# Query, key and maxima parts copied from SBUF to SBUF, and identity products where TensorE is idle

## The edit

The parts of q and k are copied from `parts` straight into the stacks, six copies as soon as either is split, with no store in between; so are the three parts of the maxima. For this the columns of wq and wk are reordered once by ScalarE, so that a partition of `parts` is (dimension, head). ScalarE may write `parts` again when the copies have landed. The sa and ca columns are computed directly by 16 small products. TensorE multiplies the identity by itself into a spare bank: 10 times ahead of `c_ready`, 3 times after the first `h_cols`, 12 times ahead of the first fill. Constants move between and within engines, and the loads of the first expert's weights and the stores of the null rows move from unit 1 to unit 3.

```diff
-    "constants": (None, None, None, (-0.539, 0.064)),
-    "ones": (None, None, None, (0.164, 1.16)),
+    "constants": (None, None, None, (-0.5, -0.5)),
...
+        wqk_rows = z_all[0][:, 0:2 * DK * D].rearrange("p (w j n) -> p w j n", w=2, j=DK)
...
-                sp.dma_start(wqk_sb[:, n], w.rearrange("(j p) n -> p j n", p=P)).then_inc(attn_w_loaded, 16)
+                sp.dma_start(wqk_rows[:, n], w.rearrange("(j p) n -> p j n", p=P)).then_inc(qk_loaded, 16)
...
-                    sp.dma_start(mod_dram[:, :], mod_rows[:, 0:5 * D]).then_inc(mod_stored, 16)
+                    sp.dma_start(mod_dram[:, :], mod_rows[:, 2 * D:5 * D]).then_inc(mod_stored, 16)
...
                     sp.wait_ge(low_ready, 2 * u + w + 1)
-                    sp.dma_start(split_dram[u, w], parts[w]).then_inc(parts_stored[w], 16)
-                    if w == 1:
-
-                        for v in range(2):
-                            sp.wait_ge(parts_stored[v], 16 * (u + 1))
-                            if u >= STACKS:
-
-                                sp.wait_ge(st_filled, 2 * SLOTS * (u - STACKS + 1))
-                            stack = (q_stack, k_stack)[v][u % STACKS]
-                            for g in range(NTERMS):
-                                part = (Q_PART, K_PART)[v][g]
-                                src = split_dram[u, v, :, part, :].rearrange("(h d) t -> d h t", d=HD)
-                                sp.dma_start(stack[g * HD:(g + 1) * HD, :, :], src).then_inc(stack_loaded[u % STACKS], 16)
-                    if early < EARLY and u == 1 and w == 1:
+                    if u >= STACKS:
+
+                        sp.wait_ge(st_filled, 2 * SLOTS * (u - STACKS + 1))
+                    stack = (q_stack, k_stack)[w][u % STACKS]
+                    for g in range(NTERMS):
+                        part = (Q_PART, K_PART)[w][g]
+                        sp.dma_start(stack[g * HD:(g + 1) * HD, :, :], parts[w][:, part, :]).then_inc(stack_loaded[w][u % STACKS], 16)
+                    if early < EARLY and u == 3 and w == 1:
                         load_weights(early, first_w_loaded)
                         early += 1
+                        sp.wait_ge(pool_const, NULL_MADE)
+                        sp.dma_start(routed_dram[NULL_ROW:NULL_ROW + P, :], null_rows[:, :]).then_inc(null_stored, 16)
+                        sp.dma_start(sum_dram[N:N + P, :], null_rows[:, 0:D]).then_inc(x1_stored, 16)
...
-                    sp.dma_start(max_dram[u], max_parts[:, :, :]).then_inc(max_stored, 16)
-                    sp.wait_ge(max_stored, 16 * (u + 1))
-                    sp.dma_start(q_stack[u % STACKS][KS:KB, :, :],
-                                 max_dram[u].rearrange("h a t -> a h t")).then_inc(max_loaded[u % STACKS], 16)
+                    for a in range(3):
+                        sp.dma_start(q_stack[u % STACKS][KS + a:KS + a + 1, :, :],
+                                     max_parts[:, a, :]).then_inc(max_loaded[u % STACKS], 16)
...
+            act.wait_ge(qk_loaded, 32)
+            for n in range(2):
+                act.activation(wqk_sb[:, n].rearrange("p j (a d h) -> p (j a) d h", a=2, d=HD),
+                               wqk_rows[:, n].rearrange("p j (a h d) -> p (j a) d h", a=2, d=HD),
+                               ACT.Copy).then_inc(qk_turned, 1)
...
                     if u >= 1:
-                        act.wait_ge(parts_stored[w], 16 * u)
+                        act.wait_ge(stack_loaded[w][(u - 1) % STACKS], 16 * NTERMS * stack_turn(u - 1))
...
                     if u >= 1:
-                        act.wait_ge(max_stored, 16 * u)
+                        act.wait_ge(max_loaded[(u - 1) % STACKS], 16 * 3 * stack_turn(u - 1))
...
+            def keep_busy(count):
+
+                for _ in range(count):
+                    pe.matmul(st[2][:, :], identb[:, :], identb[:, :].unsqueeze(1).to_broadcast([P, 4, P]),
+                              start=True, stop=True)
+
...
+            pe.wait_ge(pool_const, IDENT_MADE + 1)
+            keep_busy(10)
             pe.wait_ge(c_ready, 1)
...
-            modulation(0)
-
-            pe.wait_ge(setup_dve, 3)
+            pe.wait_ge(wmod_loaded[0], 16)
             for m in range(4):
-                ins = pe.transpose(misc2[0][:, m * B:(m + 1) * B], mod_rows[:, m * P:(m + 1) * P], ident[0:B, 0:B])
+                for j in range(DK):
+                    ins = pe.matmul(mx[0][:, m * B:(m + 1) * B], wmod_sb[:, j, m * P:(m + 1) * P], c_silu[:, j, :],
+                                    start=(m == 0 and j == 0), stop=(m == 3 and j == DK - 1), skip_group_check=True)
             ins.then_inc(setup_mm, 1)
...
+                    if b == 0 and j == DK - 1:
+                        keep_busy(3)
...
                     if n == 0 and u == 0:
+                        keep_busy(12)
                         pe.wait_ge(pool_const, CAUSAL_MADE)
                         pe.wait_ge(mod_ready, 1)
                     if n == 0:
-                        pe.wait_ge(stack_loaded[u % STACKS], 16 * 2 * NTERMS * stack_turn(u))
+                        for v in range(2):
+                            pe.wait_ge(stack_loaded[v][u % STACKS], 16 * NTERMS * stack_turn(u))
...
                     for i in range(TT):
-                        own(dve.bn_stats(stats[:, i, :], xs[:, b * TT + i, :]))
-                        ins = dve.bn_aggr(moments[:, i, :], stats[:, i, :])
-                        if i < TT - 1:
-                            own(ins)
-                    ins.then_inc(stats_ready, 1)
+                        dve.bn_stats(stats[:, i, :], xs[:, b * TT + i, :]).then_inc(stats_ready, 1)
+                    for i in range(TT):
+                        dve.wait_ge(stats_ready, 2 * TT * b + TT + i)
+                        dve.bn_aggr(moments[:, i, :], stats[:, i, :]).then_inc(stats_ready, 1)
...
-                    dve.memset(k_stack[key[1]][96:128, :, :].bitcast(F32), TWO_ONES).then_inc(ones_made, 1)
...
```

More of the change, by code:

```diff
@@ L161, in attention_steps @@
             spread(s, "constants", [("constants", 1)])
-            spread(s, "ones", [("ones", n) for n in range(STACKS)])
         if s == -2:
@@ L217, in sem @@
             return ctx.enter_context(nc.semaphore(name))
-        split_dram = nc.dram_tensor("split_dram", [UNITS, 2, P, 3, T], BF16)
-        max_dram = nc.dram_tensor("max_dram", [UNITS, HU, 3, T], BF16)
-        mod_dram = nc.dram_tensor("mod_dram", [B, 5 * D], F32)
+        mod_dram = nc.dram_tensor("mod_dram", [B, 3 * D], F32)
         gb_dram = nc.dram_tensor("gb_dram", [B, D], F32)
@@ L347, in build @@
         attn_w_loaded = sem("attn_w_loaded")
+        qk_loaded = sem("qk_loaded")
+        qk_turned = sem("qk_turned")
         first_w_loaded = sem("first_w_loaded")
@@ L368, in build @@
         low_ready = sem("low_ready")
-        parts_stored = [sem(f"parts_stored{w}") for w in range(2)]
-        stack_loaded = [sem(f"stack_loaded{i}") for i in range(STACKS)]
+        stack_loaded = [[sem(f"stack_loaded{w}_{i}") for i in range(STACKS)] for w in range(2)]
         mx_filled = sem("mx_filled")
@@ L375, in build @@
         mlow_ready = sem("mlow_ready")
-        max_stored = sem("max_stored")
         max_loaded = [sem(f"max_loaded{i}") for i in range(STACKS)]
@@ L415, in build @@
         STEPS = attention_steps()
-        IDENT_MADE, CAUSAL_MADE, V0_MADE, NULL_MADE, V1_MADE, CONSTS = 2, 4, 5, 6, 7, 15
+        IDENT_MADE, CAUSAL_MADE, V0_MADE, NULL_MADE, CONSTS = 2, 4, 5, 6, 15
         ON_ACT = ("h_cols", "values", "z_cols", "h2_cols", "router")
@@ L492, in _ @@
             for key in STEPS:
[L493 to L496, removed]
                 if key[0] == "weights":
@@ L513, in _ @@
                     sp.dma_start(mods[:, :, :, :].rearrange("p b m d -> p b (m d)"),
-                                 mod_dram[:, 2 * D:5 * D].partition_broadcast(P)).then_inc(mods_loaded, 16)
+                                 mod_dram[:, :].partition_broadcast(P)).then_inc(mods_loaded, 16)
                 if key[0] == "split":
@@ L601, in _ @@
             made(CAUSAL_MADE)
+            own(pool.memset(v_rows[0], 0.0))
+            const(pool.memset(v_rows[0][:, :, :, HD:HD + 1], 1.0))
+            made(V0_MADE)
+            pool.memset(k_stack[0][96:128, :, :].bitcast(F32), TWO_ONES).then_inc(ones_made, 1)
+            pool.wait_ge(ones_made, 1)
             def early_constants():
-                own(pool.memset(v_rows[0], 0.0))
-                const(pool.memset(v_rows[0][:, :, :, HD:HD + 1], 1.0))
-                made(V0_MADE)
+                pool.wait_ge(xn_ready, TT)
                 own(pool.memset(null_rows[:, :], 0.0))
@@ L610, in early_constants @@
                 made(NULL_MADE)
[L612 to L615, removed]
                 own(pool.memset(earlier[:, :], 1.0))
@@ L629, in late_constants @@
                 const(pool.memset(before[:, 0, :], 0.0))
+            def late_constants():
+                pool.wait_ge(low_ready, 2)
```

(38 more changed lines are left out.)

## What the kernel has to compute

```python
mod = (silu(c) @ wmod).reshape(4, 6, 1, 256)         # sa, ca, ga, sb, cb, gb
h = layernorm(x) * (1 + ca) + sa                     # x: 4 x 512 x 256
x = x + ga * attention(h, Wq, Wk, Wv, Wo)            # causal softmax, 16 heads of 16
h = layernorm(x) * (1 + cb) + sb
x = x + gb * moe(h, gate_w, w1, w3, w2)              # 8 experts, F = 512, top 2 of a softmax
```

## The kernel as it stood

| what | value |
|---|---|
| time, median of 3 (range) | 569.39 us (566.31 to 570.6) |
| the profiled execution: its own time, its span | 568.03 us, 566.3 us |
| TensorE busy, share of the span | 497.4 us, 88% |
| VectorE, ScalarE, GpSimd busy | 327.7, 179.4, 220.5 us |
| TensorE busy from 100 to 150 us | 49.24 us |
| row-maximum reductions, VectorE (line 1254) | 176, mean 637 ns |
| load of one stack term, 128 KB | 96, median 6.0 us from issue to landing |
| store of one unit's q or k parts, 384 KB | 16, median 2.3 us from issue to landing |
| mean granted TensorE clock over the span | 0.923 |

### Profiler output for the unedited kernel

The page is one execution under the profiler, slowest core; times in us unless marked ns, Lnnn a source line. Parts: engine busy times, 40 slices in busy tenths (PEclk is TensorE's granted clock), DMA queues, the critical chain, the costliest instruction groups (busy, mean ns, idle before and its releaser), DMA issues.

```text
span 566.3 us, 10081 instructions
## 1 busy us (share of the span) xinstructions
PE 497.4 (88%) x3514; PEld 359.1 (63%) x3514; DVE 327.7 (58%) x738; ACT 179.4 (32%) x374; POOL 220.5 (39%) x235
## 2 busy tenths in 40 slices
PE   3959697999998989989986599799999999999990
PEld 1432353456554655546534488799999999999980
DVE  4358664875889776788256356855444453544420
ACT  1330153765566645755751311010110101011100
POOL 3320010221342265145418604764544445156542
PEclk9985597999999998999996689899999999999995
DMA  8299644724556091929267403754444344635321
GB/s 290 100 160 213 153 109 60 143 34 100 70 116 96 32 188 59 140 75 363 97 230 248 130 21 60 174 93 78 69 74 72 70 75 69 198 62 85 55 39 19
DMA packets 48177, 64.00 MB, mean 113 GB/s; under 512 B 5364, under 2 KB 38332, under 8 KB 48096
## 3 DMA queue, kind: packets, MB, share of 16 engines
q1 hardware_dynamic: 39104, 48.88, 36.4%
q0 software_dynamic: 9024, 14.47, 15.1%
HBM read 44.05 MB, written 21.39 MB: 116 GB/s over the span
## 4 chain that ended last, share of the span: by engine, by line
PE 48%; DMA 21%; issue 10%; DVE 10%; POOL 4%; SPq 3%; ACT 2%; DVEq 0%; POOLq 0%; ACTq 0%
PE mx L854 17%; DMA out<-xs,arena 9%; PE st L864 6%; DMA arena<-split_dram 6%; PE pv L975 5%; PE mx L931 4%; PE st L958 3%; SPq L531 3%; PE misc L910 3%; DMA split_dram<-arena 3%; PE mx L935 2%; PE misc L997 2%; DMA out<-sum_dram 2%; DVE row_max L1254 1%; PE st L962 1%
## 5 line engine op out<-in xcount | busy, mean ns | idle before, releaser
L854 PE MATMUL mx<-arena 128*128 128x128 f32 x1248 | 157.0, 281 | 8.8 <-DVE arena L1158 8.8
L854 PEld LDWEIGHTS mx<-arena 128*128 128x128 f32 x1248 | 152.6, 197 | 12.1 <-DVE arena L1158 10.4
L1254 DVE TENSOR_REDUCE row_max<-mx 128x1 f32<-128x512 f32 (+3 forms) x176 | 108.3, 637 | 42.4 <-PE mx L935 40.6
L776 ACT ACTIVATE arena<-st 128x512 f32<-128x512 f32 (+1 forms) x176 | 92.7, 555 | 55.6 <-PE st L962 53.2
L1164 DVE TENSOR_TENSOR arena<-arena,mx 128x512 f32<-128x512 f32 x39 | 26.8, 687 | 106.9 <-PE mx L854 106.9
L931 PE MATMUL mx<-arena 96*128 96x128 bf16 (+3 forms) x256 | 70.1, 332 | 21.1 <-DMA arena<-split_dram 15.9
L725 ACT ACTIVATE arena<-mx 128x512 f32<-128x512 f32 x39 | 23.3, 597 | 200.7 <-PE mx L854 200.7
L864 PE MATMUL st<-arena 128*128 x312 | 73.9, 380 | 0.9 <-DVE xs L1180 0.9
L650 POOL DMA_INDIRECT sum_dram<-xs,arena x26 | 41.4, 1593 | 75.4 <-DVE xs L1180 74.8
L958 PE MATMUL st<-arena 99*128 99x512 bf16 (+3 forms) x256 | 63.0, 307 | 0.0
L931 PEld LDWEIGHTS mx<-arena 96*128 96x128 bf16 x256 | 22.6, 104 | 63.7 <-DVE row_max L1254 27.5
(11 more groups left out here) (178 smaller groups left out, 537.1 us busy)
## 6 DMA issues: line engine op xcount, KB each, us to landing
arena<-split_dram SPq DMA_DIRECT2D x96, 128.0 KB, 6.0
arena<-w SPq DMA_DIRECT2D x24, 512.0 KB, 8.7
split_dram<-arena SPq DMA_DIRECT2D x16, 384.0 KB, 2.3
arena<-routed_dram SPq DMA_DIRECT2D x39, 129.5 KB, 2.1
xs<-x SPq DMA_DIRECT2D x4, 512.0 KB, 8.8
sum_dram<-xs SPq DMA_DIRECT2D x4, 512.0 KB, 10.1
arena<-wmod SPq DMA_DIRECT2D x3, 512.0 KB, 6.4
mods<-mod_dram SPq DMA_DIRECT2D x1, 1536.0 KB, 8.6
```

What stands on the lines that cost most here:

```text
L776: act.activation(probs[k][:, h0:h0 + nh, :], src, ACT.Exp).then_inc(exp_done, 1)
L854: ins = pe.matmul(bank[:, i * P:(i + 1) * P], up_w[k % 2][:, which, j, i * P:(i + 1) * P], xg_cols[:, j, :], start=(i == 0 and j == 0), st ...
L1254: dve.tensor_reduce(row_max[:, u % 2, i, h0:h0 + nh], mx[f % 2][:, 0:nh * w].rearrange("p (h s) -> p h s", h=nh), AX_X, ALU.max).then_inc( ...
```

## Timing with the edit

The kernel now needs 7.4% more time.

The changed kernel takes 610.93 us (median of 4, 606.21 to 614.05) against 568.12 us (median of 4, 566.31 to 570.6): ratio 1.0743, 95% interval 1.0644 to 1.0843, so it is slower by 7%. The profiled execution took 613.93 us, with a span of 612.2 us.

The account below looks back on a forecast made before the run. TensorE was taken to set the pace from about 100 us, waiting for data before, with start shifts carrying through to the end. Four gains, 18.5 us, less 2.5 us for ScalarE's hold gave net 16 us: 553 us, range 543 to 565 us.

Parts of the forecast that it names:

- the 5.5 us: Unit 0's start: gain from having no store and issuing q's six copies as soon as q is split, some 5.5 us.
- 2.5 us in all: Cost set against the gains: ScalarE waits for the copies of the parts to land before writing the next unit's parts and exponentials.
- the 6.5 us: ScalarE, held until the copies into the stack land, was to wait up to 6.5 us longer.
- the other side: Slower case: ScalarE loses, say, 4 us at each of seven later units, 28 us against 18.5, ending near 579 us; slower 0.06.
- the 18.5 us of the sum: Four gains together: unit 0's earlier start, its fills 2 us, unit 1's copies 4 us, unit 2's store and wait 3 us.
- The first projections: Unit 0's start: projections taking 6.23 us would run at the later pace of 3.60 us, gaining 2.6 us.
- The first fill: Unit 0's first maxima fill, at 41.02 us before, would start near 31.5 us after the first gain.
- the 2 us that were forecast: Unit 0's fills at clock 0.50: TensorE kept awake leaves VectorE's 22 reductions as limit, 14 us for 16.3.
- TensorE's 98% "from about 100 us on": Whole kernel: TensorE sets the pace from about 100 us on, busy 98% of the time, and waits for data before.

## Looking back

### Why the prediction was wrong

Forecast was 553 us, 16 us faster; measured was 610.93 us, 42.8 us slower. The main cause is one that the prediction did not have: the order of the one DMA queue. The six copies of the q of units 3, 5 and 7 may start only when a stack is free, and they now stand in the queue ahead of the maxima of the unit that is scored next. The first of these maxima were ready at 100.9 us and issued at 108.50 us, and TensorE, which needs them for its next scores, stood still for 9.0 us. This came three times, 27.4 us in all, and behind the three waits TensorE worked at a granted clock of 0.50 for 4.5, 16.0 and 8.0 us. With nothing changed but the maxima put ahead of those copies, the time fell from 610.93 to 571.72 us, by 39.2 us. And the kernel before, still over DRAM, showed the same three waits, 26.3 us, once its q loads were put at that place in the queue; it took 613.97 us where 565.39 us were measured beside it, though waits for its stores to land are in that too. The main cost therefore lies not in the copy from SBUF to SBUF but in the place of its wait.

The step that failed: the prediction took it as a gain alone, some 5.5 us, that the store is gone and q's six copies are issued as soon as q is split; it put the wait that moves with them at nothing. For units 0 to 2 there is no such wait, since their stacks are free. From unit 3 on "as soon as" means "as soon as a stack is free", and everything behind in the queue waits as well. The queue's rows of the kernel before showed it, and were not read for this: q's store, the maxima's store and load, k's store, and only then the twelve loads that need the stack. The store to DRAM, which looked like pure detour, was also what let q leave its buffer and the maxima pass.

Even where no stack is waited for, the 5.5 us were not there. From the queue's first DMA for unit 0 until its stack had landed took 15.2 us in the changed kernel and 15.8 us in the kernel before, a gain of 0.6 us: the store went, but issuing a copy took a median of 0.61 us where a load took 0.43, and there are twelve of them.

The held buffers were seen but priced too low. The prediction gave 2.5 us in all to ScalarE's wait until the copies of the parts have landed. A second pair of buffers, which takes that wait away, brought 17.4 us to the changed kernel (593.49 us) and 16.6 us to the one with the maxima ahead (555.17 us). ScalarE's waits were 39.5 us in eight pieces of up to 5.7 us, near the 6.5 us that the prediction named as the most for one. What was wrong was the trust that nearly all of it would be hidden. VectorE subtracts what ScalarE writes, and its next row maxima stand behind that, so TensorE's waits for VectorE at fills, transposes and projections were 25.4 us, and 7.0 us with the second pair of buffers. On the exponentials, which the prediction named, TensorE's scores waited 0.2 us. The price that the prediction named for the other side, 4 us at each of seven later units, 28 us, was too high for this part; its sign came true mostly by the queue, which it did not contain.

The gains were there, but smaller. With the maxima ahead and the second pair of buffers the kernel took 555.17 us, ratio 0.9771 to the kernel before, so everything else in the change is worth 13.2 us against 568.40 us, not the 18.5 us of the sum (the later load of the first expert's weights, which came with the second pair of buffers, is in that too). That this lies near the forecast of 553 us is no confirmation: two more edits were needed for it. How the 13.2 us divide is not shown. The first projections fell from 6.23 to 3.87 us, as forecast. The first fill, forecast near 31.5 us, came at 41.73 us in the changed kernel: the stack had landed at 34.8 us, but unit 1's parts waited for unit 0's copies until 34.91 us, and twelve identity products, 4.5 us, then stood ahead of the fill. With the second pair of buffers and the maxima ahead it came at 35.19 us. The clock was kept only in part: from 40 to 50 us the granted clock was 0.84 where it had been 0.50, from 50 to 60 us it was 0.50 in both. Unit 0's fills, from the first to the transposes of their maxima, still took 15.3 us (41.73 to 57.01) where they had taken 17.0 us (41.02 to 58.02), near the 2 us that were forecast. And TensorE's 98% "from about 100 us on" is true of 100 to 150 us; from 250 to 350 us it was busy for 81.5 of 100 us in the kernel before.

The identity products are neither the cause nor, as far as these runs resolve, a gain in the total: without them the changed kernel took 613.18 us, and the one with both edits 556.70 us against 555.17 us. The first score came 3.1 us earlier with them in the changed kernel (67.92 against 71.02 us) and 0.9 us earlier with both edits.

The account of the loss: the queue's order 39.2 us and the held parts 16.6 us, less 13.2 us for the rest, is 42.6 us, where 42.8 were measured. This sum closes by construction, since its terms are differences along one row of kernels; what supports it is that the second pair of buffers was worth nearly the same with either order of the queue, 17.4 and 16.6 us.

### What to carry to other kernels

When a DMA's wait moves ahead in a queue, list what stands behind it in that queue and when each of those is needed: a wait for a free buffer holds them all. An intermediate store that looks like a detour may be what frees the source early and keeps a wait late; before it is taken out, give the source a second buffer and move the wait behind what is urgent. And do not put spare work ahead of a wait in an engine's order without seeing that the wait is longer: here the stack was there before twelve products of 4.5 us began, though in the total these runs do not resolve that cost.

### What was not expected of the hardware

Issuing one copy of 128 KB from SBUF to SBUF, from 128 partitions into 16, took a median of 0.61 us on the queue, where the load of the same term from DRAM took 0.43 us; six of them hold the queue for 3.8 us. Landing was hardly faster: 5.3 us against 6.0 us in the median.

The three waits of TensorE cost about half as much again as their length. In the stretch of 8.9 us without a product the mean granted clock was 0.69, in the 4.5 us after it 0.50, and then 0.99 again; behind the other two waits, as long, it stayed at 0.50 for 16.0 and 8.0 us. Over the whole kernel, with 27.4 us of these waits, the same 3,547 matmuls took 13.5 us longer than in the kernel without them.
